# Attention, ternary FFN, differential attention and experts on eight cores: first transfers on two queues, an early feed of zeros, and quarter steps to the differential keys

## The chip, the cores and the metric

One Trainium2 chip with 8 cores (two dies of four). Every core runs the same program on its own data: two cores share one batch element of 1024 tokens, and each ends with its half of the tokens of the last two stages. No data goes from core to core. The metric is the device time in microseconds of the slowest core. All profiles are of one execution.

## What is computed

Float32, batch 4, 1024 tokens, width 128, 16 heads of 8:

```python
x = _layernorm(x + _L0_attn_ref(x, ...))   # 4 pre-norm layers: causal attention with ALiBi, then FFN 128-512-128 (gelu), final norm
x = _layernorm(x + _L0_ffn_ref(x, ...))    # silu(x@w1.T*s)*(x@w2.T*s), gelu(h1), gelu(h2), w3: ternary weights
x = _layernorm(x + _L1_attn_ref(x, ...))   # differential attention: two softmaxes over 8 heads each, x1 - lambda*x2
x = _layernorm(x + _L1_ffn_ref(x, ...))    # 8 experts, gelu(x@w1+b1)@w2+b2, the one of the highest route taken, times its probability
```

## The kernel before

**Tiles and blocks.** The 1024 tokens of a core are 8 tiles of 128, in three blocks: block 0 is tiles 0 to 3, block 1 is tiles 4 and 5, block 2 is tiles 6 and 7. For each layer and block a "side" k does the work around attention (k = 0, 1, 2 are the first projections of blocks 0, 1, 2): `norm` takes the layer norm in steps (`stats` and `moments` on VectorE, `root` on GpSimd as a power of -0.5, then one `norm` a tile on VectorE), `turn2` transposes the result on TensorE (L1334), `copy` brings it from PSUM to `xnT` on ScalarE (L1541), and TensorE projects q and k (L1393) and v (L1404).

**Parts.** Scores need float32 accuracy from bf16 operands. So q and k are each split in three bf16 parts: `part1` (ScalarE, L1572), `rest` (the subtraction, L1826 on VectorE for side 0 and L1183 on GpSimd for the others), `part2` (ScalarE, L1579), `part3` (L1831 or L1189). Each part is then moved by DMA from SBUF to SBUF into the rows of `q_buf` and `k_buf` that the score matmuls read. `Q_PARTS = (0, 0, 0, 1, 2, 1)` and `K_PARTS = (1, 2, 0, 0, 0, 1)` say which part goes to which of six row blocks: part 0 is moved three times, part 1 twice, part 2 once, for q and for k. That is twelve DMAs a side, all issued by SyncE in `load(k, part)` (L889 is the helper `move_part`). `load` waits for the part of both q and k, then issues q's and k's. ScalarE's `part1` of side 2 first waits, in `moved`, until side 1's transfers have landed, since both sides use the same buffers.

**Units.** Attention runs in units: one layer, one block, a team of four heads; 60 in all, four for each block. For a unit TensorE writes scores (L1251, with masks at L1280), VectorE takes maxima (`maxima`, L1692 and L1686) and the maximum of each row (`found`, L1702), GpSimd splits it in two bf16 halves (`split`, L1100 and L1102), TensorE turns it (`turn_max`, L1321), VectorE copies it out (`max_out`, L1717), and SyncE moves it as a row of maxima into `q_buf` (`max_rows`, L1033). Then TensorE writes the turned scores, with the maximum already subtracted by that row (L1264), ScalarE takes exp (L1590), and TensorE multiplies with the values (L1309). GpSimd normalises.

**Order.** A planner (`make_plan`, class `Plan`) holds every task with its engine, its cost in us, what it comes after, and a rank. It runs a list schedule once, at build time: when an engine is free, it takes the ready task of lowest rank, ties by the order in which tasks were added. The result is one fixed order per engine, which the program then follows; on the chip each task waits on semaphores. An engine that waits for a task holds up all tasks behind it, also those that are ready. `landed` tells the planner when x's tiles are there: `at = (3.7, 6.8, 6.8)[a.blk]`. `late` spreads later weights over SyncE from 30 us on. TensorE's score and turned-score matmuls fill the gaps between other items.

**Start.** SyncE issues all first loads in `set_up_loads`: x's first half (L918), weights and rows (L920), the identity (L921), x's second half (L922), constants and the extra rows of q and k. TensorE waits for all memsets and does four matmuls of zeros (L1518).

**Differential keys.** After the ternary FFN of half h (tiles 0 to 3, then 4 to 7), `w3` gives two tiles at a time; `t_scale`, `t_add` and `t_stats` follow. `t_moments`, `t_root` (L1193), `t_norm` (L1870), `p_turn` (L1334), `t_copy` out (L1607), the projection `pk` (L1454) and the splits `pk1` (L1628), `pk_rest` (L1875), `pk2` (L1633), `pk3` (L1880) then go over all four tiles, 512 columns, at once. `keys(h, part)` on SyncE moves the parts. Differential units first work on the keys of half 0, while half 1 is on its way.

## Time and profile before

| | us |
|---|---|
| median of 3 runs (818.59 to 819.09) | 818.95 |
| the profiled execution | 819.64 |
| its span, first to last instruction of core 0, the slowest | 817.8 |
| spans of the eight cores | 809.2 to 817.8 |
| busy on core 0: TensorE / VectorE / ScalarE / GpSimd | 748.0 / 602.7 / 552.6 / 186.3 |

The engines are PE (TensorE matmul), PEld (TensorE weight load, beside PE), DVE (VectorE), ACT (ScalarE), POOL (GpSimd) and SPq (SyncE issuing a DMA). L12 is line 12 of the program. Times of rows count from the span's start. A float32 matmul stands as two records. The granted clock is a share of TensorE's full 2.4 GHz; 0.50 is 1.2 GHz. Names stand as out<-in.

### The profile page before, as it was taken

How to read it: one execution, taken by the hardware profiler on the slowest of the kernel's cores; microseconds unless marked ns; L12 is line 12 of the kernel's file. 1: busy time of each engine (PE TensorE's matmuls, PEld its weight loads, DVE VectorE, ACT ScalarE, POOL GpSimd, SP SyncE). 2: the span in 40 equal slices, each digit the busy share in tenths (PEclk: the TensorE clock that was granted, in tenths of full speed). 3: DMA queues.
4: the chain of work that ended last, by engine and by line, in shares of the span. 5: the costliest groups of instructions: out<-in, count | busy, mean ns of one | idle time of the engine just before them, and what ended most of it. 6: DMA issues, size and time to landing. Idle time of an engine off the chain costs nothing.

```text
span 817.8 us, 22431 instructions; the slowest of 8 cores (809.2 to 817.8 us)
## 1 busy us (share of the span) xinstructions
PE 748.0 (91%) x7840; PEld 424.7 (52%) x7840; DVE 602.7 (74%) x1485; ACT 552.6 (68%) x1063; POOL 186.3 (23%) x307
## 2 busy tenths in 40 slices
PE   4599999999989999999899999988999988997996
PEld 2354465565545555545555545543554433344996
DVE  3789879898987999878899888951053688991433
ACT  2247868979785888987877888794333374778552
POOL 1213123224312231513331421230010011410000
PEclk9769999999999999999999999999999998999999
DMA  5454312010100210010210020020013120000000
GB/s 109 123 149 153 96 28 79 3 45 3 45 2 9 79 36 12 14 32 9 79 45 3 6 66 3 9 80 6 1 52 109 53 60 2 2 3 1 1 7 8
DMA packets 38569, 33.19 MB, mean 41 GB/s; under 512 B 6976, under 2 KB 33600, under 8 KB 38208
## 3 DMA queue, kind: packets, MB, share of 16 engines
q1 hardware_dynamic: 38464, 31.76, 14.1%
q8 instruction: 70, 1.15, 0.6%
q14 instruction: 35, 0.29, 0.1%
HBM read 16.23 MB, written 0.26 MB: 20 GB/s over the span
## 4 chain that ended last, share of the span: by engine, by line
PE 70%; DVE 9%; issue 8%; ACT 7%; SPq 2%; DMA 2%; POOL 1%; POOLq 0%; ACTq 0%; DVEq 0%
PE psum L1309 18%; PE psum L1251 11%; PE psum L1264 9%; PE psum L1430 7%; DVE parts L1692 6%; ACT probs L1590 5%; PE psum L1363 4%; PE psum L1371 4%; PE psum L1280 3%; SPq L889 2%; PE psum L1497 2%; PE psum L1393 2%; PE psum L1506 2%; PE psum L1420 2%; PE psum L1334 2%
## 5 line engine op out<-in xcount | busy, mean ns | idle before, releaser
L1692 DVE TENSOR_REDUCE parts<-psum 128x4 f32<-128x512 f32 (+1 forms) x704 | 402.9, 619 | 66.4 <-PE psum L1251 45.7
L1590 ACT ACTIVATE probs<-psum 128x512 f32<-128x512 f32 (+1 forms) x736 | 377.2, 586 | 110.1 <-PE psum L1264 53.8
L1251 PE MATMUL psum<-k_buf,q_buf 64*128 64x512 bf16 (+3 forms) x896 | 196.4, 344 | 14.5 <-issue 3.5
L1309 PE MATMUL psum<-probs,v_aug 128*18 128x256 f32 (+3 forms) x2816 | 192.0, 387 | 12.1 <-ACT probs L1590 11.2
L1264 PE MATMUL psum<-q_buf,k_buf 64*128 64x256 bf16 (+3 forms) x1408 | 190.5, 275 | 4.8 <-DMA q_buf<-maxT 2.4
L1251 PEld LDWEIGHTS psum<-k_buf,q_buf 64*128 64x128 bf16 x896 | 61.8, 95 | 111.6 <-ACT probs L1590 33.5
L1280 PE MATMUL psum<-eye,later 64*128 64x128 bf16 (+1 forms) x1280 | 114.2, 210 | 0.0
L1309 PEld LDWEIGHTS psum<-probs,v_aug 128*18 128x18 f32 x2816 | 65.1, 97 | 77.6 <-ACT probs L1590 26.8
L1264 PEld LDWEIGHTS psum<-q_buf,k_buf 64*128 64x128 bf16 x1408 | 73.7, 95 | 54.3 <-ACT probs L1590 18.6
L1280 PEld LDWEIGHTS psum<-eye,later 64*128 64x128 bf16 x1280 | 85.5, 97 | 20.9 <-issue 2.8
L1100 POOL CAST max_bf<-neg_max 128x8 bf16<-128x8 f32 (+1 forms) x60 | 11.9, 198 | 269.7 <-DVE neg_max L1702 243.9
L1136 POOL TENSOR_TENSOR o_rec<-o_sum,minus_one 128x16 f32<-128x16 f32 (+1 forms) x15 | 53.7, 3582 | 34.7 <-DVE o_sum L1727 34.5
L1686 DVE TENSOR_REDUCE parts<-psum 128x4 f32<-128x512 f32 (+1 forms) x96 | 54.2, 594 | 6.9 <-PE psum L1280 6.5
L1662 ACT ACTIVATE k_buf<-psum,eb 128x256 f32<-128x256 f32 x64 | 26.6, 471 | 23.9 <-PE psum L1497 22.3
L1371 PE MATMUL psum<-f,hid 128*128 128x128 f32 x256 | 38.7, 298 | 2.6 <-ACT hid L1547 1.2
L1363 PE MATMUL psum<-xnT,f 128*128 128x256 f32 (+1 forms) x96 | 37.3, 489 | 0.2 <-ACT xnT L1541 0.2
L1371 PEld LDWEIGHTS psum<-f,hid 128*128 128x128 f32 x256 | 33.4, 203 | 7.7 <-DVE parts L1692 4.0
L1741 DVE TENSOR_TENSOR x<-xb,psum 128x256 f32<-128x256 f32 (+1 forms) x24 | 12.1, 505 | 27.3 <-PE psum L1371 20.4
L1176 POOL TENSOR_TENSOR rstd<-var_eps,neg_half 128x2 f32<-128x2 f32 (+1 forms) x30 | 24.2, 808 | 28.3 <-DVE var_eps L1769 24.7
L1541 ACT ACTIVATE hid<-psum,lcols 128x256 f32<-128x256 f32 (+1 forms) x48 | 25.5, 551 | 6.3 <-PE psum L1363 5.8
L1430 PE MATMUL psum<-k_buf,th 128*128 128x512 f32 x64 | 29.0, 598 | 0.3 <-ACT k_buf L1617 0.3
L1991 DVE TENSOR_TENSOR xhat<-psum,lrows 128x256 f32<-128x256 f32 x16 | 6.8, 425 | 29.3 <-PE psum L1506 24.2
(167 smaller groups left out, 794.5 us busy)
## 6 DMA issues: line engine op xcount, KB each, us to landing
k_buf<-k_part SPq DMA_DIRECT2D x36, 128.0 KB, 2.4
q_buf<-q_part SPq DMA_DIRECT2D x60, 64.0 KB, 2.0
q_buf<-q_part SPq DMA_DIRECT2D x24, 128.0 KB, 2.4
k_buf<-k_part SPq DMA_DIRECT2D x48, 64.0 KB, 2.1
f<-in_layer_f SPq DMA_DIRECT2D x8, 256.0 KB, 3.6
th<-in_tern_h SPq DMA_DIRECT2D x2, 1024.0 KB, 7.7
f<-in_moe_w SPq DMA_DIRECT2D x8, 256.0 KB, 3.4
th<-in_moe_w SPq DMA_DIRECT2D x8, 256.0 KB, 3.1
```

The costliest lines, as they stand in the source:

```text
L1136: nc.gpsimd.tensor_tensor(o_rec[:, p, 0:nt], sums[:, :, :, HD], minus_one[:, 0:nt, :], ALU.pow).then_inc(A["o_step"], 1)
L1251: mm = nc.tensor.matmul(b[:, col:col + m], queries_of(u)[rows, pair, r * P:(r + 1) * P], k_buf[rows, u.layer % 2, pair, kb * HALF:kb * HAL ...
L1264: mm = nc.tensor.matmul(b[:, col:col + w], k_buf[rows, u.layer % 2, pair, j * P:(j + 1) * P], queries_of(u)[rows, pair, c0:u.W], start=beg ...
L1280: return nc.tensor.matmul(dst, later[rows, turned, part, :], ones, start=False, stop=ends)
L1309: mm = nc.tensor.matmul(bank(PV_BANK)[32 * h:32 * h + SUMS, c0:u.W], v_augs[u.layer % 2][:, j, u.team // 2 * TEAM + h, (HD + 1) * u.part:( ...
L1363: nc.tensor.matmul(dst[:, 0:a.W], f1[:, a.ffn, f * P:(f + 1) * P], turned_of(a), start=True, stop=True)\
L1371: mm = nc.tensor.matmul(dst[:, token_cols(t)], hids[a.chain][:, f, token_cols(t)], f2[:, a.ffn, f, :], start=f == 0, stop=f == FT - 1)
L1430: mm = nc.tensor.matmul(dst, w[:, i, f * P:(f + 1) * P], src(h)[:, i, :], start=i == 0, stop=i == FT - 1)
L1590: nc.scalar.activation(probs[:, at % PROBS, 0:u.seen(i)], b, ACT.Exp).then_inc(A["exp_done"], 1)
L1662: nc.scalar.activation(experts_hidden(b, n)[:, f, :], src, ACT.Gelu_apprx_tanh, bias=eb1[:, n, f:f + 1])\
L1686: taken = nc.vector.tensor_reduce(parts[:, r, h:h + 3:2, c:c + m // P], b[:, 0:2 * m].rearrange("p (h c k) -> p h c k", h=2, k=P), op=ALU. ...
L1692: taken = nc.vector.tensor_reduce(parts[:, r, h, c:c + m // P], b[:, col:col + m].rearrange("p (c k) -> p c k", k=P), op=ALU.max, axis=AX.X)
```

## The change

The first three parts' transfers of a side become tasks of their own for q and for k (`load(k, x, part)`, in the new `move_in`), each waiting only for its own part. Those of side 0's k are issued by ScalarE, behind side 0's second part of k; all others stay on SyncE. Side 2's parts come behind `split` of unit 0 in the planner. The due times of x are 3.9, 10.9, 10.9. TensorE starts with 13 matmuls of zeros as soon as the zeros are set, and does 3 more behind side 0's transposes. From the moments on, the steps to the differential keys go over two tiles at a time, the key transfers still over four; queries, values and own tiles of the second half come behind its last key part. ScalarE does one small exp behind the second half's `pk2`. The planner's costs of transposes (0.22 a tile to 0.03 + 0.11 a tile; 1.25 to 0.47 for the ternary turn), of masks (0.08 a bank to 0.054 a mark) and of loads (0.55 to 0.63 or 0.72 an issue, landing 3.0 to 2.4) change too. Cut to its core:

```diff
-            item(("turn", k), 0.22 * nt, [("normalise", g) for g in sorted({u.stack for u in team})] + behind, ("copy", k, "turn"))
+            item(("turn", k), 0.03 + 0.11 * nt, [("normalise", g) for g in sorted({u.stack for u in team})] + behind, ("copy", k, "turn"))
...
-                at = (3.7, 6.8, 6.8)[a.blk]
+                at = (3.9, 10.9, 10.9)[a.blk]
                 add("SP", ("landed", k), 0.0, (), 0, at=at)
...
-            moved = [("load", a.prev.index, part) for part in range(3)] if behind2 else []
+            moved = [("load", a.prev.index, x, part) for x in "qk" for part in range(3)] if behind2 else []
+            if (l, a.blk) == (0, NBLK - 1):
+                moved.append(("split", 0))
...
             for part in range(3):
-                add("SP", ("load", k, part), 0.55 * (2 * (3 - part) + (part == 0 and l > 0)), [(f"part{part + 1}", k, x) for x in "qk"] + exps, 1, lands=3.0)
+                for x in "qk":
+                    add("ACT" if (k, x) == (0, "k") else "SP", ("load", k, x, part), 0.63 * (3 - part + (part == 0 and l > 0 and x == "q")),
+                        [(f"part{part + 1}", k, x)] + exps + ([("part2", k, x)] if (k, x) == (0, "k") else []), 1, lands=2.4)
...
-                needs = [("load", into[u.layer, blk].index, part) for blk in range(u.blk + 1) for part in range(3)]
+                needs = [("load", into[u.layer, blk].index, x, part) for blk in range(u.blk + 1) for x in "qk" for part in range(3)]
...
+            marks = len(u.diagonals("score", i))
...
-            add("PE", ("score", n, i), 0.012 + cols / 2400 + 0.08 * masked, needs, 9, signals=("ring_full",), takes=True,
+            add("PE", ("score", n, i), 0.012 + cols / 2400 + 0.054 * marks, needs, 9, signals=("ring_full",), takes=True,
...
-        add("DVE", ("t_moments", h), 0.85, [("t_stats", h, t) for t in range(HT)], 1, signals=("t_moments",) * HT + ("t_var",))
-        add("POOL", ("t_root", h), 1.0, [("t_moments", h)], 0, signals=("t_rstd",))
-        for t in range(HT):
-            add("DVE", ("t_norm", h, t), 0.34, [("t_root", h)], 1, signals=("t_xhat",))
-        item(("p_turn", h), 1.25, [("t_norm", h, t) for t in range(HT)], ("t_copy", h, "out"), 1)
-        add("ACT", ("t_copy", h, "out"), act_cost(HALF), [("p_turn", h), ("up", h, FT - 1)], 0, signals=("emptied",),
-            frees=("p_turn", h))
-        was = [("pk3", 0)] if h else []
+        was = [("pk3", 0, i) for i in range(2)] if h else []
         moved = [("keys", 0, part) for part in range(3)] if h else []
-        item(("pk", h), 0.87, [("t_copy", h, "out")], ("pk_rest", h), 1)
-        item(("pq", h), 0.87, [("t_copy", h, "out")], ("pq_out", h), 1)
-        item(("pv", h), 1.2, [("t_copy", h, "out")], ("pv_out", h), 1)
-        add("ACT", ("pk1", h), act_cost(HALF) + 0.09, [("pk", h)] + was + moved, 0, signals=("pk1",))
-        add("DVE", ("pk_rest", h), dve_cost(HALF), [("pk1", h)] + was, 1, signals=("pk_rest",), frees=("pk", h))
-        add("ACT", ("pk2", h), act_cost(HALF) + 0.04, [("pk_rest", h)], 0, signals=("pk2",))
-        add("DVE", ("pk3", h), dve_cost(HALF), [("pk2", h)], 1, signals=("pk3",))
+        for i in range(2):
+            mine = range(2 * i, 2 * i + 2)
+            add("DVE", ("t_moments", h, i), 0.4, [("t_stats", h, t) for t in mine], 1, signals=("t_moments",) * 2 + ("t_var",))
+            add("POOL", ("t_root", h, i), 0.7, [("t_moments", h, i)], 0, signals=("t_rstd",))
+            for t in mine:
+                add("DVE", ("t_norm", h, t), 0.28, [("t_root", h, i)], 1, signals=("t_xhat",))
+            item(("p_turn", h, i), 0.25, [("t_norm", h, t) for t in mine], ("p_copy", h, i), 1)
+            add("ACT", ("p_copy", h, i), act_cost(2 * P), [("p_turn", h, i), ("up", h, FT - 1)], 0, signals=("emptied",),
+                frees=("p_turn", h, i))
+            item(("pk", h, i), 0.44, [("p_copy", h, i)], ("pk_rest", h, i), 1)
+            add("ACT", ("pk1", h, i), act_cost(2 * P) + 0.09, [("pk", h, i)] + was + moved, 0, signals=("pk1",))
+            add("DVE", ("pk_rest", h, i), dve_cost(2 * P), [("pk1", h, i)] + was, 1, signals=("pk_rest",), frees=("pk", h, i))
+            add("ACT", ("pk2", h, i), act_cost(2 * P) + 0.04, [("pk_rest", h, i)], 0, signals=("pk2",))
+            add("DVE", ("pk3", h, i), dve_cost(2 * P), [("pk2", h, i)], 1, signals=("pk3",))
+        copied = [("p_copy", h, i) for i in range(2)]
+        last_keys = [("pk3", h, i) for i in range(2)] if h else []
+        item(("pq", h), 0.87, copied, ("pq_out", h), 1)
+        item(("pv", h), 1.2, copied, ("pv_out", h), 1)
         for part, after in enumerate(("pk1", "pk2", "pk3")):
-            add("SP", ("keys", h, part), 0.55 * (3 - part), [(after, h)] + end, 1, lands=3.0)
-        add("DVE", ("pq_out", h), 3 * dve_cost(HALF // 2) + 0.15, [("pq", h)], 1, signals=("q_step",) * 3, frees=("pq", h))
+            add("SP", ("keys", h, part), 0.72 * (3 - part), [(after, h, i) for i in range(2)] + end, 1, lands=2.4)
+        add("DVE", ("pq_out", h), 3 * dve_cost(HALF // 2) + 0.15, [("pq", h)] + last_keys, 1, signals=("q_step",) * 3, frees=("pq", h))
-        add("DVE", ("own", h), 0.75, [("t_norm", h, t) for t in range(HT)], 6, signals=("own_step",) * 2)
-        add("DVE", ("pv_out", h), 2 * dve_cost(HALF // 2), [("pv", h)] + pv, 2, signals=("pv_out",) * 2, frees=("pv", h))
+        add("DVE", ("own", h), 0.75, [("t_norm", h, t) for t in range(HT)] + last_keys, 6, signals=("own_step",) * 2)
+        add("DVE", ("pv_out", h), 2 * dve_cost(HALF // 2), [("pv", h)] + pv + last_keys, 2, signals=("pv_out",) * 2, frees=("pv", h))
+    add("ACT", ("exp_table",), 0.2, [("pk2", 1, i) for i in range(2)], 0, table="exp")
...
+        def move_in(e, k, x_, part):
+
+            a = sides[k]
+            l, name = a.project, ("part1", "part2", f"part3{int(k == 0)}")[part]
+            task = (f"part{part + 1}", k, x_)
+            if part == 0 and l > 0 and x_ == "q":
+                u = last_of[CAUSAL, l - 1, a.blk]
+                e.wait_ge(A["exp_done"], u.st0 + len(u.st))
+                e.dma_start(q_bufs[a.blk][MAX_ROW::ROW_BLOCKS], q_extra[0, 0, :, :, a.cols]).then_inc(A[f"q_loaded{a.blk}"], 16)
+            e.wait_ge(C[name], value(name, task))
+            if x_ == "q":
+                move_part(e, part, q_parts[a.chain][:, part, 0:a.W], q_bufs[a.blk], Q_PARTS, A[f"q_loaded{a.blk}"])
+            else:
+                move_part(e, part, k_parts[a.chain][:, part, 0:a.W], k_buf[:, l % 2, :, a.cols], K_PARTS, A[f"k_loaded{a.blk}"])
+
...
-                def load(k, part):
-                    a = sides[k]
-                    l, thirds = a.project, f"part3{int(k == 0)}"
-                    if part == 0 and l > 0:
-                        u = last_of[CAUSAL, l - 1, a.blk]
-                        sp.wait_ge(A["exp_done"], u.st0 + len(u.st))
-                        sp.dma_start(q_bufs[a.blk][MAX_ROW::ROW_BLOCKS], q_extra[0, 0, :, :, a.cols])\
-                            .then_inc(A[f"q_loaded{a.blk}"], 16)
-                    if part < 2:
-                        name = ("part1", "part2")[part]
-                        sp.wait_ge(C[name], max(value(name, (name, k, x)) for x in "qk"))
-                    else:
-                        sp.wait_ge(C[thirds], max(value(thirds, ("part3", k, x)) for x in "qk"))
-                    move_part(sp, part, q_parts[a.chain][:, part, 0:a.W], q_bufs[a.blk], Q_PARTS, A[f"q_loaded{a.blk}"])
-                    move_part(sp, part, k_parts[a.chain][:, part, 0:a.W], k_buf[:, l % 2, :, a.cols], K_PARTS,
-                              A[f"k_loaded{a.blk}"])
+                def load(k, x_, part):
+                    move_in(sp, k, x_, part)
...
-                    sp.wait_ge(R[name], value(name, (name, h)))
+                    sp.wait_ge(R[name], max(value(name, (name, h, i)) for i in range(2)))
...
+                def tern_root(h, i):
+                    g.wait_ge(N["t_var"], value("t_var", ("t_moments", h, i)))
+                    nc.gpsimd.tensor_tensor(rstd[:, quarter_tiles(h, i)], var_eps[:, quarter_tiles(h, i)], neg_half[:, 0:2], ALU.pow)\
                         .then_inc(N["t_rstd"], 1)
...
+                def keep_busy(n):
+
+                    for t in range(n):
+                        nc.tensor.matmul(bank(PV_BANK)[:, token_cols(t)], zeros[:, :], zeros[:, :], start=True, stop=True)
...
                     turn_tiles(dst, xhat[:, a.own, :])
+                    if k == 0:
+                        keep_busy(3)
...
+                def turn_projected(h, i):
+                    dst = into_bank(("p_turn", h, i))
+                    pe.wait_ge(N["t_xhat"], max(value("t_xhat", ("t_norm", h, t)) for t in range(2 * i, 2 * i + 2)))
+                    turn_tiles(dst, x[:, quarter_tiles(h, i), :])
+
+                def differential_keys(h, i):
+                    dst = into_bank(("pk", h, i))
+                    pe.wait_ge(C["emptied"], value("emptied", ("p_copy", h, i)))
+                    nc.tensor.matmul(dst[:, 0:2 * P], dwi[:, D:2 * D], xnT[:, quarter_cols(h, i)], start=True, stop=True).then_inc(C["full"], 1)
+
+                def differential_queries(h):
+                    dst = into_bank(("pq", h))
+                    pe.wait_ge(C["emptied"], max(value("emptied", ("p_copy", h, i)) for i in range(2)))
+                    nc.tensor.matmul(dst, dwi[:, 0:D], xnT[:, tern_cols(h)], start=True, stop=True).then_inc(C["full"], 1)
...
+                pe.wait_ge(S0["memset"], 2)
+                keep_busy(13)
                 pe.wait_ge(S0["memset"], MEMSETS)
-                for t in range(4):
-                    nc.tensor.matmul(bank(PV_BANK)[:, token_cols(t)], zeros[:, :], zeros[:, :], start=True, stop=True)
...
+                def projected_copy(h, i):
+                    e.wait_ge(C["full"], max(value("full", item) for item in (("p_turn", h, i), ("up", h, FT - 1))))
+                    nc.scalar.activation(xnT[:, quarter_cols(h, i)], bank_of(("p_turn", h, i))[:, 0:2 * P], ACT.Identity)\
+                        .then_inc(C["emptied"], 1)
...
+                def pk1(h, i):
+                    mine = slice(2 * P * i, 2 * P * (i + 1))
                     if h:
-                        e.wait_ge(R["pk3"], value("pk3", ("pk3", 0)))
+                        e.wait_ge(R["pk3"], max(value("pk3", ("pk3", 0, n)) for n in range(2)))
                         e.wait_ge(R["keys0"], MOVED)
                     else:
                         moved(into[LAYERS - 1, 0])
-                    e.wait_ge(C["full"], value("full", ("pk", h)))
-                    nc.scalar.activation(k_part[:, 0, :], bank_of(("pk", h)), ACT.Identity, bias=tcols[:, T_BK:T_BK + 1])\
+                    e.wait_ge(C["full"], value("full", ("pk", h, i)))
+                    nc.scalar.activation(k_part[:, 0, mine], bank_of(("pk", h, i))[:, 0:2 * P], ACT.Identity, bias=tcols[:, T_BK:T_BK + 1])\
                         .then_inc(R["pk1"], 1)
...
+                def exp_table():
+
+                    nc.scalar.activation(lam_exp[:, 0, :], neg_half[:, 0:HEADS // 2], ACT.Exp)
```

## Rows read from the trace of the kernel before

**Rows 1.** The page: busy us, share of the span and instructions of each engine.

```profile
PE 748.0 (91%) x7840; PEld 424.7 (52%) x7840; DVE 602.7 (74%) x1485; ACT 552.6 (68%) x1063; POOL 186.3 (23%) x307
```

**Rows 2.** Spans and mean granted clock of three cores.

```profile
core 0: 817.8 us, clock 0.973
core 1: 810.6 us, clock 0.975
...
core 4: 814.9 us, clock 0.973
```

**Rows 3.** Timeline, core 0, 0 to 31 us: start, duration, engine, line, count, idle before.

```profile
0.90 0.20 POOL L931 MEMSET zeros<- 128x128 f32 x1
...
3.00 2.07 PE L1518 MATMUL psum<-zeros 128*128 128x128 f32 x8 [3.00 <-POOL rank L938]
...
5.76 1.01 POOL L1176 TENSOR_TENSOR rstd<-var_eps,neg_half 128x4 f32<-128x4 f32 x1 [2.83 <-DVE var_eps L1769]
...
11.16 1.10 DVE L1776 TENSOR_SCALAR xhat<-x,mv,rstd 128x128 f32<-128x128 f32 x4
...
12.41 1.09 PE L1334 MATMUL psum<-ident,xhat 128*128 128x128 f32 x4 [7.34 <-DVE xhat L1776]
...
13.60 0.78 ACT L1541 ACTIVATE xnT<-psum,lcols 128x512 f32<-128x512 f32 x1 [11.36 <-PE psum L1334]
...
14.52 3.75 PE L1393 MATMUL psum<-xnT,wi 128*128 128x512 f32 x4 [1.02 <-ACT xnT L1541]
...
21.36 0.63 ACT L1579 ACTIVATE k_part<-k 128x512 bf16<-128x512 f32 x1 [0.55 <-DVE k L1826]
...
26.77 0.61 SPq L889 DMA_DIRECT2D k_buf<-k_part  x1
...
30.10 0.61 PE L1251 MATMUL psum<-k_buf,q_buf 64*128 64x512 bf16 x2
```

**Rows 4.** Timeline, core 0, 37 to 45 us.

```profile
37.69 0.21 DVE L1702 TENSOR_REDUCE neg_max<-parts 128x16 f32<-128x64 f32 x1
...
38.51 0.42 ACT L1572 ACTIVATE q_part<-q 128x256 bf16<-128x256 f32 x1 [8.63 <-DMA k_buf<-k_part]
...
40.24 0.20 POOL L1100 CAST max_bf<-neg_max 128x16 bf16<-128x16 f32 x1
...
44.91 0.61 PE L1264 MATMUL psum<-q_buf,k_buf 64*128 64x512 bf16 x2 [1.59 <-DMA q_buf<-maxT]
```

**Rows 5.** Timeline, core 1, 27 to 41 us.

```profile
27.68 0.61 PE L1251 MATMUL psum<-k_buf,q_buf 64*128 64x512 bf16 x2
...
35.27 0.21 DVE L1702 TENSOR_REDUCE neg_max<-parts 128x16 f32<-128x64 f32 x1
...
37.19 0.20 DVE L1717 COPY maxT<-psum 32x128 bf16<-32x128 bf16 x1
...
40.19 0.61 PE L1264 MATMUL psum<-q_buf,k_buf 64*128 64x512 bf16 x2 [1.38 <-DMA q_buf<-maxT]
```

**Rows 6.** Timeline, core 4, its first scores.

```profile
27.20 0.61 PE L1251 MATMUL psum<-k_buf,q_buf 64*128 64x512 bf16 x2
```

**Rows 7.** Chain that ended last, core 0, 0 to 45 us: start, duration, what.

```profile
3.07 7.85 DMA x<-in_x
...
43.05 1.77 DMA q_buf<-maxT
```

**Rows 8.** Busy time, TensorE clock, DMA share and GB/s of one stretch, core 0.

```profile
26.00:28.00 2.00, 1.14 (x4) 0.87 (x5) 0.00 (x0) 0.56 (x1) 0.45 (x1) 0.65 0.75 203
```

**Rows 9.** Timeline, core 0, 643 to 676 us.

```profile
653.71 1.02 POOL L1193 TENSOR_TENSOR rstd<-var_eps,neg_half 128x4 f32<-128x4 f32 x1 [5.19 <-DVE var_eps L1865]
...
659.90 1.12 PE L1454 MATMUL psum<-xnT,dwi 128*128 128x512 f32 x2
...
670.52 5.57 DVE L1692 TENSOR_REDUCE parts<-psum 128x4 f32<-128x512 f32 x9 [3.54 <-PE psum L1251]
```

**Rows 10.** Waits of TensorE over the span: total us, times, longest.

```profile
PE psum L1264 <- DMA q_buf<-maxT: 2.4, 2, 1.6
```

92 lines of the change are left out of this document (42 added, 50 removed).

## The prediction, made before the change was run

> **What bounds the kernel now.** I read the engines' table first, then the spans of the cores, the timeline of the first 45 us on three cores, the chain that ended last, and the timeline of the differential keys. TensorE (PE) is busy 748.0 of 817.8 us [rows 1]. It has some 70 us to give, so I looked for where it idles, and the timeline shows it at the start: core 0's first matmul of attention is at 30.10. The eight cores run one program with one order, yet differ, and that is a free experiment. Core 1 ends 7.2 us before core 0 [rows 2]. Its first scores (the L1251 matmuls) start at 27.68 and its first turned scores (L1264) at 40.19, against 30.10 and 44.91 [rows 3, 4, 5]. From the first turned score to the end core 0 takes 772.9 us and core 1 770.4. So what is lost before the first turned score is not made up later, and what is won there should reach the end. Core 4 is the sharper case: its first score is the earliest of the three, 27.20 [rows 6], but it needs 787.7 us from there, as core 0 does (787.7), while core 1 needs 782.9. The reader is to see that two things are wrong at the start: a late first score, and, on cores 0 and 4, a second stall just after it.
>
> **The change part by part.** *Order of the first steps.* The planner thinks that x's second half (blocks 1 and 2) is there at 6.8 us; the chain shows it landing at 10.93 (3.07 + 7.85) [rows 7]. VectorE (DVE) has block 1's statistics queued ahead of block 0's four norms, so these start at 11.16 although GpSimd had their rstd at 6.77 (5.76 + 1.01) [rows 3]. With the due time of 10.9, block 0's norms come first in the planner's order. They then start at about 6.85 and end at 7.95; TensorE's transposes follow 0.15 later, as now, at 8.1: 4.3 us earlier. No work covers this wait now.
>
> *TensorE fed zeros.* Four zero matmuls take 2.07 us now, 0.52 each [rows 3]. Thirteen take 6.7 us at that pace. They start once the memset of the zeros is done, at 1.10 (0.90 + 0.20) and no longer with the last memset at 3.00, so they end at 7.9 or, once the clock has risen, earlier, and delay nothing. What they buy is pace: block 0's q and k projections take 3.75 us [rows 3], two matmuls of 512 columns. A pair of records of the same shape takes 1.12 us at 660 us, so two matmuls about 1.95 [rows 9]. The granted clock column calls both stretches 1.00, but the durations are a factor of two apart, and I trust the durations: the early ones ran at 1.2 GHz. Gain 1.8 us there and 0.4 on the transposes. The bound from the other side is nothing, where the clock has not risen by 8 us. The three more zero matmuls behind block 0's transposes (0.8 us at the fast pace) lie beside ScalarE's copy of 0.78 us and its hand-overs, 1.02 in all; at the slow pace they would cost 0.6 us.
>
> So: transposes 8.1 to 8.75, copy to 9.65, q and k from 9.8 to 11.7. ScalarE then makes the copy of k, the first parts of q and k and the second of q (four passes over 512 columns, 0.63 each by the row of such a pass, to 14.3) and, behind DVE's rest of k, the second part of k, which ends at 15.2 by my count (now at 21.99) [rows 3]. The change since the copy is 6.8 us.
>
> *Two queues.* Block 0's parts are 12 transfers, issued one by one on SyncE (SP), each 0.61 + 0.04 us [rows 3], and none before both first parts are there. The last is issued at 26.77 and the first score starts 3.33 later. In the change q's six go on SP, each as its own part is ready, and k's six on ScalarE's (ACT's) queue behind k's second part: 15.2 + 3.9 = 19.1 for the six. Behind them on ACT stand block 1's copy, k copy and splits. The planner puts tasks of rank 0 ahead of a load of rank 1; by hand I find four of them between the loads, 0.42 [rows 4] to 0.6 us each, 1.9 in all. The last issue then starts at about 20.3 and the first score at 23.6, 6.5 us earlier. No row has a DMA issued by ACT: its price is taken from SP, with twice that as the upper bound (+3.9 us). The lower bound is no task in between, 21.7. With everything on SP but q and k apart, 12 issues from 13 us would give 23.5: the second queue itself is worth 0 to 2 us, not more.
> The DMA engines are busy 0.75 of the time at 203 GB/s in the stretch where SP issues without a pause [rows 8]. The Trainium skill, page "DMA: Bandwidth & Descriptors", section "Issuing engines are not separate DMA queues", speaks against this part: transfers from several engines run on the same 16 DMA engines, and only issue time is saved, usually small beside the transfer. By that rule alone (nothing won by the second queue) the first score would be at 23.5 by the count with one queue and the time still 807; the row leaves the two queues together at most a quarter more than SP's rate.
>
> *Third block's parts behind the first split.* Unit 0's maximum is found at 37.90 on core 0, but GpSimd splits it only at 40.24 [rows 4]. It stands behind block 2's two subtractions, which wait for ScalarE's first part of block 2, and this for the landing of block 1's transfers at 38.4 [rows 4]. Then SP has block 2's transfers ahead of the row of maxima, which goes at 43.05 and lands 1.77 later [rows 7]. In the change the split comes first. On core 1 it is not delayed, and the maxima are out of PSUM 1.9 us after the find (35.48 to 37.39) [rows 5]. The row of maxima goes at the find + 1.9; first turned score 1.87 later. Here core 0 gains 3.3 us more (9.7 - 6.5). Block 2's transfers go later against the split; what covers that is three more units of block 0 and four of block 1. ACT's parts of block 2 now stand nearer to the first exponentials, 0.4 us each.
>
> The first turned score: 23.6 + 7.8 (first score to find, as now) + 1.9 + 1.9 = 35.2 instead of 44.91.
>
> *Quarter steps to the differential keys.* Now the root of four tiles takes 1.02 us, four norms about 1.1, the key projection 1.12, then three ACT and two DVE passes over 512 columns [rows 3, 9]. With two tiles last in line each shrinks (ACT 0.63 to 0.42 [rows 3, 4], matmul by 0.56, norms by 0.55, the root by some 0.3, the rest by 0.2 each): 2.5 us in all. DVE idles 3.54 us for these keys before 670.52 [rows 9]. After that DVE is the busier engine, so a gain of 0 to 2.7 us; I take 1.5. The price is 1.2 us more fixed cost on ACT and on DVE, in a stretch where ACT has room. The extra exp of eight elements costs 0.2 us on ACT. The copies to q, x_own and v now wait for the last keys; they are needed later than the keys.
>
> *Planner's prices.* Transposes and masks get other prices, so the order of 748 us of TensorE work changes in detail. Nothing in the trace prices that. I take 0, with 4.8 us either way as a bound, the difference between cores 0 and 1 from first score to end under one order.
>
> **Sum.** From core 0: 35.2 + 772.9 - 1.5 = 806.6. From core 1: 23.6 + 782.9 - 0.9 (its row of maxima still waited for SP) - 1.5 = 804.1. The slowest core counts, so I stay nearer the first: a span of 805.9. The profiled execution took 819.64 us for a span of 817.8, 1.84 around it, and the median is 818.95, so 0.69 less: 807.0 us.
>
> **The rivals.** *ACT's queue is dear* (0.12): an issue there takes twice 0.65 us and holds block 1's tasks up: +3.9, 811 us. For it: ACT has a chain of its own work; against: SP's steady 0.61. *The start is given back in the middle* (0.14): the new order wastes 4.8 us and the keys give nothing: 813.5. For it: core 4, early and still long. Against: in its case the loss has a visible cause, the late split. *More is won* (0.05): no tasks between the loads, keys 2.7, and core 1's rest: 802.5. *It does not do what it says* (0.03): stats of block 1 stay ahead of the norms and the clock has fallen again; only the split remains, and it moves under 1 us: 818.5. *Slower* (0.04): the new order makes the turned scores wait for the rows of maxima. Now TensorE waits 2.4 us for them in all, over 60 units [rows 10]. With q's and k's loads as separate tasks, SP can slip a load of 1.9 us ahead of such a row. It decides from about 12 us of such waits, 0.2 us a unit, where the gain is gone; a load of 1.9 us ahead of the row in 8 units costs 15 us and gives 822.
>
> **How the numbers follow.** The forecast has 0.62, with 803.5 to 811 as its own range (first score at 21.7 to 25.5, keys 0 to 2.7). Faster: 0.62 + 0.12 + 0.14 + 0.05 = 0.93; same 0.03; slower 0.04. A change under 0.2% (1.6 us) cannot be told from none. The range of 8 in 10 is 802 to 814: it takes in the dear queue and the given-back start.
>
> **What would show it.** Right: the first norms at 6.9 us, q and k projections in some 2 us, first score at 21.7 to 25.5, the split of unit 0 within 0.5 us of its find, first turned score at 33 to 38 on all cores, DVE's wait ahead of the second keys' scores under 2 us, and a rest of about 770 us behind the first turned score. Wrong: an ACT issue longer than 0.7 us, block 2 waited for by TensorE, a granted clock at half for more than the 20 us after the first score, or a rest above 775.

## The result and the profile after

The changed kernel takes 811.5 us (median of 811.26, 811.48 and 811.68) against 818.95 for the kernel before in the same session: ratio 0.991, 95% interval 0.9893 to 0.9927, 7.5 us less. The expectations of the experiments below reckon with 811.6 and 7.4. The forecast was 807.0, in a range of 802 to 814. Executions in which the chip held a die at a lower clock are left out here and below, and of such executions only the cores at the full clock enter the means over cores, which leaves e5 and e6 with spans of cores but no time of their own.

From the page of the changed kernel: engines' busy time, then the DMA queues, of which q10 is ScalarE's and new.

```profile
PE 749.6 (93%) x7868; PEld 426.5 (53%) x7868; DVE 599.8 (74%) x1491; ACT 551.9 (68%) x1070; POOL 187.0 (23%) x309
...
q1 hardware_dynamic: 37600, 30.97, 14.6%
...
q10 hardware_dynamic: 864, 0.79, 0.4%
```

Spans and granted clock of its cores:

```profile
core 0: 807.4 us, clock 0.978
core 1: 805.7 us, clock 0.978
core 2: 809.7 us, clock 0.974
...
core 4: 804.7 us, clock 0.980
```

Core 0 gained 10.4 us, core 1 only 4.9 [rows 2]. The slowest is now core 2. The mean of the eight spans went from 812.6 to 807.2.

Timeline of core 0, 0 to 36 us (start, duration, engine, line, idle before), to be laid beside [rows 3, 4]. Rows 3 leave out the row just ahead of the first score of before, at 30.10:

```profile
29.11 1.06 PE L1404 MATMUL psum<-wi,xnT 128*128 128x128 f32 x4
```

The changed kernel:

```profile
1.16 5.91 PE L1238 MATMUL psum<-zeros 128*128 128x128 f32 x26 [1.16 <-POOL minus_one L956]
...
6.92 1.11 DVE L1814 TENSOR_SCALAR xhat<-x,mv,rstd 128x128 f32<-128x128 f32 x4 [1.20 <-POOL rstd L1192]
...
8.18 0.63 PE L1355 MATMUL psum<-ident,xhat 128*128 128x128 f32 x4 [1.11 <-DVE xhat L1814]
...
14.49 2.11 ACTq L898 DMA_DIRECT2D k_buf<-k_part  x3
...
16.84 1.20 ACTq L898 DMA_DIRECT2D k_buf<-k_part  x2
...
20.06 0.54 ACTq L898 DMA_DIRECT2D k_buf<-k_part  x1
...
22.12 1.10 PE L1416 MATMUL psum<-xnT,wi 128*128 128x256 f32 x4 [1.33 <-ACT xnT L1566]
...
23.06 0.61 PE L1427 MATMUL psum<-wi,xnT 128*128 128x128 f32 x4
...
23.60 0.39 PE L1272 MATMUL psum<-k_buf,q_buf 64*128 64x512 bf16 x2
...
30.95 0.21 DVE L1740 TENSOR_REDUCE neg_max<-parts 128x16 f32<-128x64 f32 x1
31.22 0.21 POOL L1116 CAST max_bf<-neg_max 128x16 bf16<-128x16 f32 x1 [8.19 <-DVE neg_max L1740]
...
33.09 0.65 SPq L1049 DMA_DIRECT2D q_buf<-maxT  x1
...
35.86 0.61 PE L1285 MATMUL psum<-q_buf,k_buf 64*128 64x512 bf16 x2 [0.70 <-DVE parts L1730]
```

The norms start at 6.92, the first score at 23.60, the split stands 0.06 us behind its find, and the first turned score is at 35.86, 9.05 us earlier than before. From there to the end core 0 takes 771.5 us. But core 0 was the kernel before's worst case. Core 2 of the changed kernel:

```profile
9.63 1.95 PE L1416 MATMUL psum<-xnT,wi 128*128 128x512 f32 x4 [0.36 <-ACT xnT L1566]
...
22.01 2.04 PE L1416 MATMUL psum<-xnT,wi 128*128 128x256 f32 x4 [1.33 <-ACT xnT L1566]
23.85 1.06 PE L1427 MATMUL psum<-wi,xnT 128*128 128x128 f32 x4
24.84 0.61 PE L1272 MATMUL psum<-k_buf,q_buf 64*128 64x512 bf16 x2
```

On every core of both kernels the first score stands in TensorE's order behind the third block's q, k and v projections, and it starts without idle time as these end: it waits for them, and not for the transfers of the first block's parts. In this execution the q and k pair of the changed kernel takes 1.10 us on cores 0, 3, 4 and 7, and on cores 1, 2, 5 and 6 it takes 2.04 to 2.05, with a granted clock of 0.50 from 20 to 25 us. The first score comes at 23.4 to 24.6 on the former, at 24.8 to 25.4 on the latter. Over all cores the first score went from 28.8 to 24.5 on the mean, the first turned score from 42.1 to 36.9, and what follows it from 770.5 to 770.3: nothing in the remaining 770 us shows the quarter steps.

Between 60 and 550 us the granted clock of the kernel before falls to half once or twice on most cores, for about 3.4 us each time. Core 0, busy time of the engines, TensorE's clock, DMA share and GB/s, first of the kernel before, then of the kernel of e7 below:

```profile
105.00:110.00 5.00, 4.88 (x36) 4.56 (x37) 2.68 (x7) 2.52 (x5) 1.95 (x1) 0.66 0.07 22
245.00:250.00 5.00, 5.00 (x42) 3.85 (x41) 2.97 (x7) 0.89 (x3) 0.13 (x1) 0.66 0.02 3
```

```profile
105.00:110.00 5.00, 5.00 (x76) 3.29 (x72) 4.78 (x15) 2.73 (x6) 1.28 (x1) 1.00 0.01 3
245.00:250.00 5.00, 4.59 (x68) 2.48 (x60) 4.19 (x9) 3.86 (x9) 0.73 (x1) 1.00 0.00 0
```

At half the clock, 3.4 us lose 1.7 us of TensorE's work. Cores 0 and 4 of the kernel before, which have the two longest spans [rows 2], are the two with two such stretches. Over its cores the loss is 1.9 us on the mean; in the changed kernel it is 0.2.

### The profile page after: what moved, and what is told of

It reads as the page before. It is cut to its first block, busy times and chain, and to the rows that moved or that the text cites. A ratio compares the mean times of both kernels' runs of the same rounds, so it can differ in the third digit from the quotient of the medians.

```text
span 809.7 us, 22490 instructions; the slowest of 8 cores (804.7 to 809.7 us)
## 1 busy us (share of the span) xinstructions
PE 749.6 (93%) x7868; PEld 426.5 (53%) x7868; DVE 599.8 (74%) x1491; ACT 551.9 (68%) x1070; POOL 187.0 (23%) x309
## 4 chain that ended last, share of the span: by engine, by line
PE 73%; ACT 9%; issue 8%; DVE 8%; DMA 1%; SPq 0%; POOL 0%; ACTq 0%; POOLq 0%; DVEq 0%
PE psum L1330 19%; PE psum L1272 12%; PE psum L1285 9%; PE psum L1453 7%; ACT probs L1615 6%; DVE parts L1730 5%; PE psum L1392 4%; PE psum L1384 4%; PE psum L1301 4%; PE psum L1355 2%; PE psum L1416 2%; PE psum L1522 2%; PE psum L1531 2%; PE psum L1443 2%; PE psum L1350 1%
## 5 line engine op out<-in xcount | busy, mean ns | idle before, releaser
L1272 PE MATMUL psum<-k_buf,q_buf 64*128 64x512 bf16 (+3 forms) x896 | 192.8, 342 | 14.9 <-ACT probs L1615 5.1
L1330 PE MATMUL psum<-probs,v_aug 128*18 128x256 f32 (+3 forms) x2816 | 192.7, 387 | 10.4 <-ACT probs L1615 8.9
L1285 PE MATMUL psum<-q_buf,k_buf 64*128 64x256 bf16 (+3 forms) x1408 | 187.1, 274 | 4.8 <-ACT probs L1615 1.6
L1272 PEld LDWEIGHTS psum<-k_buf,q_buf 64*128 64x128 bf16 x896 | 62.1, 95 | 108.8 <-issue 34.5
L1301 PE MATMUL psum<-eye,later 64*128 64x64 bf16 (+1 forms) x1280 | 114.5, 208 | 0.0
L1285 PEld LDWEIGHTS psum<-q_buf,k_buf 64*128 64x128 bf16 x1408 | 72.0, 94 | 58.0 <-ACT probs L1615 26.1
L1152 POOL TENSOR_TENSOR o_rec<-o_sum,minus_one 128x16 f32<-128x16 f32 (+1 forms) x15 | 53.8, 3586 | 37.7 <-DVE o_sum L1765 37.5
L1392 PE MATMUL psum<-f,hid 128*128 128x128 f32 x256 | 36.8, 287 | 2.8 <-ACT hid L1572 2.3
L1384 PE MATMUL psum<-xnT,f 128*128 128x256 f32 (+1 forms) x96 | 36.6, 489 | 0.1
L1392 PEld LDWEIGHTS psum<-f,hid 128*128 128x128 f32 x256 | 31.1, 191 | 8.1 <-DVE parts L1730 3.7
L1192 POOL TENSOR_TENSOR rstd<-var_eps,neg_half 128x2 f32<-128x2 f32 (+1 forms) x30 | 24.2, 808 | 37.2 <-DVE var_eps L1807 37.1
```

The costliest lines, as they stand in the source:

```text
L1152: nc.gpsimd.tensor_tensor(o_rec[:, p, 0:nt], sums[:, :, :, HD], minus_one[:, 0:nt, :], ALU.pow).then_inc(A["o_step"], 1)
L1272: mm = nc.tensor.matmul(b[:, col:col + m], queries_of(u)[rows, pair, r * P:(r + 1) * P], k_buf[rows, u.layer % 2, pair, kb * HALF:kb * HAL ...
L1285: mm = nc.tensor.matmul(b[:, col:col + w], k_buf[rows, u.layer % 2, pair, j * P:(j + 1) * P], queries_of(u)[rows, pair, c0:u.W], start=beg ...
L1301: return nc.tensor.matmul(dst, later[rows, turned, part, :], ones, start=False, stop=ends)
L1330: mm = nc.tensor.matmul(bank(PV_BANK)[32 * h:32 * h + SUMS, c0:u.W], v_augs[u.layer % 2][:, j, u.team // 2 * TEAM + h, (HD + 1) * u.part:( ...
L1384: nc.tensor.matmul(dst[:, 0:a.W], f1[:, a.ffn, f * P:(f + 1) * P], turned_of(a), start=True, stop=True)\
```

## The experiments

Since a few us matter, each kernel is also given the mean span of its cores over all its executions, with a standard error that takes each core of each execution as independent. The kernel before has 812.1 (beside e1 to e4), 812.4 (beside e5 to e8) and 811.8 (beside e9 to e12), each ±0.35, so a comparison between sessions carries up to 0.6 us more. The changed kernel has 807.05 ± 0.32, and 806.8 ± 0.4 in the session of e5 to e8. The time of a program is that of its slowest core, some 3 to 5 us above. The three stages in the table, from the profiled execution of each kernel as a mean of its cores, are bounded by ScalarE's first Exp over scores, its first gate activation behind the causal layers (Silu) and the end. The changed kernel and e5 are one program, and e7 and e9 have one order in the causal layers: their stages differ by 0.5 to 0.8 us.

| kernel | first Exp | to first gate | to the end | mean span, all executions |
|---|---|---|---|---|
| before | 42.9 | 509.3 | 260.4 | 812.1 |
| changed | 37.6 | 507.1 | 262.4 | 807.05 |
| e1 four zeros | 39.9 | 506.1 | 261.4 | 808.2 |
| e2 halves back | 37.7 | 506.9 | 263.2 | 806.8 |
| e3 k on SyncE | 37.7 | 506.1 | 262.4 | 805.8 |
| e4 third not held | 37.3 | 507.4 | 262.0 | 807.0 |
| e5 changed again | 37.7 | 506.6 | 261.8 | 806.8 |
| e6 arrival times only | 40.8 | 509.4 | 260.3 | 809.5 |
| e7 new start only | 37.5 | 504.7 | 260.7 | 803.1 |
| e8 prices only | 42.2 | 514.3 | 262.2 | 817.8 |
| e9 start and quarters | 37.7 | 503.9 | 261.0 | 802.55 |
| e10 start, k on SyncE | 37.9 | 504.2 | 260.1 | 802.2 |
| e11 start and mask prices | 36.0 | 508.4 | 261.5 | 805.2 |
| e12 one nanosecond | 37.5 | 505.0 | 260.5 | 803.75 |

**e1, four zeros.**

```diff
-pe.wait_ge(S0["memset"], 2)
-keep_busy(13)
 pe.wait_ge(S0["memset"], MEMSETS)
+keep_busy(4)
...
-                    if k == 0:
-                        keep_busy(3)
```

> The changed kernel with the 4 zero matmuls of before in place of the 13 ahead and the 3 behind the first transposes; every engine's order of work is otherwise the changed kernel's. Theory A (the prediction's sum holds for this term): the first block's q and k projections take 3.75 us each again instead of 1.95, the first score comes 3.6 us later and the kernel takes 811.6 + 3.6 = about 815. Theory B (the first score waits for the third block's projections and its SyncE loads, not for TensorE's pace at 9 us): the first score comes 0 to 1.5 us later and the kernel takes 811.5 to 813.

Measured: 811.8 us, ratio 0.9931 [0.9913, 0.9948]. TensorE on core 0:

```profile
3.00 2.08 PE L1536 MATMUL psum<-zeros 128*128 128x128 f32 x8 [3.00 <-POOL rank L962]
7.50 1.09 PE L1350 MATMUL psum<-ident,xhat 128*128 128x128 f32 x4 [2.43 <-DVE xhat L1807]
9.61 3.75 PE L1409 MATMUL psum<-xnT,wi 128*128 128x512 f32 x4 [1.02 <-ACT xnT L1559]
```

The pace is gone. The first score comes 2.3 us later on the mean of the cores (26.8 against 24.5): between the two theories. But A's 3.6 us took the 3.75 us of the pair for the time of each of its two matmuls; the prediction's own term was 1.8 + 0.4 = 2.2 us, and that is what the first score shows. The time lies in B's range, and the mean span rises by only 1.2 ± 0.4 us: about half of the 2.2 reaches the end.

**e2, halves back.** All of the quarter steps undone, among them

```diff
-        for i in range(2):
-            mine = range(2 * i, 2 * i + 2)
-            add("DVE", ("t_moments", h, i), 0.4, [("t_stats", h, t) for t in mine], 1, signals=("t_moments",) * 2 + ("t_var",))
+        add("DVE", ("t_moments", h), 0.85, [("t_stats", h, t) for t in range(HT)], 1, signals=("t_moments",) * HT + ("t_var",))
...
-    add("ACT", ("exp_table",), 0.2, [("pk2", 1, i) for i in range(2)], 0, table="exp")
```

> The changed kernel with the norm, transposes and splits of the differential keys in steps of a half again (and no load of the Exp table by hand); the order of work is the changed kernel's up to the last tenth. Theory A (the prediction): the quarter steps are worth 1.5 us, so 811.6 + 1.5 = 813.1, with VectorE's idle time ahead of the scores of the second half's keys back at 3.5 us. Theory B (the time won there is waited for elsewhere, since the rest after the first turned score is 770.3 against 770.5 us on the mean of the cores): 811.3 to 812.0.

Measured: 810.6 us (of two executions), ratio 0.9918 [0.9897, 0.9939], mean span 806.8 ± 0.25: no loss without the quarter steps. A is out in this order of work; the time itself is just under B's range.

**e3, k on SyncE.** After the plan is made:

```diff
+        for part in range(3):
+            plan.order["ACT"].remove(("load", 0, "k", part))
+            plan.order["SP"].insert(plan.order["SP"].index(("load", 0, "q", part)) + 1, ("load", 0, "k", part))
```

> The changed kernel, and its order on every engine, with the six k transfers of the first block issued by SyncE, each part behind q's, instead of by ScalarE. Theory A (the prediction: the second queue is worth 0 to 2 us): first score up to 1 us later, 811.6 to 813.6. Theory B (with both queues issuing, landings take 3.5 to 4.1 us instead of 2.4, so the second queue wins nothing, and ScalarE's 3.9 us of issuing fall away): first score within 0.3 us or earlier, 810.8 to 811.8.

Measured: 810.2 us, ratio 0.9908 [0.9891, 0.9924], mean span 805.8 ± 0.2, 1.2 less than the changed kernel. The first score is at 24.6 on the mean, 0.1 later, and again starts without idle time behind the third block's projections on every core. DMA issues of 12 to 26 us on core 0 (KB each, median us to landing), first of the changed kernel, then of this one:

```profile
q_buf<-q_part SPq DMA_DIRECT2D x6, 128.0 KB, 2.6
k_buf<-k_part ACTq DMA_DIRECT2D x6, 128.0 KB, 3.4
```

```profile
q_buf<-q_part SPq DMA_DIRECT2D x6, 128.0 KB, 2.9
k_buf<-k_part SPq DMA_DIRECT2D x6, 128.0 KB, 2.8
```

B holds in kind (its range was 810.8 to 811.8): the second queue wins nothing. Over the eight cores q's and k's transfers take 2.9 and 3.4 us to land with two queues and 2.5 and 2.5 with one, and in 12 to 20 us the DMA engines are busy 0.87 of the time at 204 GB/s against 0.73 at 187 (core 0 alone: 0.90 at 211 and 0.84 at 200). So two queues move somewhat more, though each transfer lands later, but the first score does not wait for these transfers. Why the span is shorter with one queue is not shown; against e5 the gain is 1.0 us, and each against the kernel before in its own session 0.6 ± 0.6.

**e4, third block not held.**

```diff
-            if (l, a.blk) == (0, NBLK - 1):
-                moved.append(("split", 0))
```

> The changed kernel with the third block's first parts no longer behind the first split (one entry of the planner's list taken out); the order differs only around 30 us. Theory A (the prediction, which gave 3.3 us between the first find and the first turned score to this and to the room it makes): the split comes behind GpSimd's work on the third block again, 1 to 3 us after the find, and the first turned score 2 to 3 us later: 813.5 to 815. Theory B (GpSimd is done with the third block's parts by the time of the find now, and TensorE's order is what delays the first turned score): within 0.7 us of 811.6.

Measured: 811.0 us, ratio 0.9933 [0.9908, 0.9957], mean span 807.0 ± 0.25. GpSimd on core 7, where the find is early (30.84):

```profile
31.91 0.67 POOL L1197 TENSOR_TENSOR k<-k,k_part 128x256 f32<-128x256 f32 x1
32.52 0.20 POOL L1114 CAST max_bf<-neg_max 128x16 bf16<-128x16 f32 x1
```

There the split is 1.7 us behind the start of the find; on cores 0, 1, 2, 4 and 5 it is 0.27, as on all cores of the changed kernel. The first turned score comes no later (36.6 against 36.9). B holds: block 1's transfers land earlier now, so GpSimd has most of block 2's parts behind it by the find, and holding them back wins nothing that can be measured.

**e5, the changed kernel again.**

> The changed kernel itself, beside the three below on the same chip, so that their times are read against it and not only against the kernel before. Theory A and B alike: 0.991 of the kernel before, 7.4 us less; mean span of the cores 807 us, first turned score at 36.9 us on the mean of the cores.

It has no time of its own (see above). Its 16 cores have a mean span of 806.8 ± 0.4, against 807.05 in the first session: the changed kernel repeats to the error.

**e6, arrival times only.**

```diff
-                at = (3.7, 6.8, 6.8)[a.blk]
+                at = (3.9, 10.9, 10.9)[a.blk]
```

> The kernel before with one edit, the planned arrival of x at 3.9, 10.9 and 10.9 us instead of 3.7, 6.8 and 6.8: the first norms no longer stand behind the later blocks' statistics; TensorE's and SyncE's orders are those of before. Theory A (the prediction's sum, where the norms give 4.3 us and TensorE's zeros the rest): first score 4.3 us earlier than before, 819 - 4.3 = 814.7. Theory B (the first score hangs on the third block's chain on TensorE and on SyncE's issuing, which the norms of the first block don't move as much): first score 1 to 3 us earlier, 816 to 818.

24 core spans give 809.45 ± 0.45, 3.0 less than before in the same session. The norms start at 6.4 to 6.9 us, but the first score only 2.0 us earlier (26.7 on the mean of all eight cores): B. TensorE's order is that of before, and here the start's gain does go to the end: first turned score 2.5 us earlier, stages behind the first Exp unchanged (509.4 and 260.3).

**e7, the new start only.** The kernel before with the arrival times, the zeros, q's and k's transfers as tasks of their own (k's on ScalarE, price 0.63 each) and the third block held; halves and old prices stay.

> The kernel before with the whole new start (arrival times, zeros, transfers on two queues with their new prices, the third block's parts behind the first split) but with the old prices of turns and masks and the keys in halves. Theory A (the prediction: prices 0, quarter steps 1.5 us): 811.6 + 1.5 = 813.1. Theory B (the start gives all of the 7.4 us, prices and quarter steps nothing): 811.6 within 0.7 us. Theory C (the new prices re-order the middle for the better and cover for a start that gives less): 814 or more.

Measured: 808.0 us (of two executions), ratio 0.9881 [0.9857, 0.9904], mean span 803.1 ± 0.4: faster than the changed kernel by 3.9 us on the mean (3.7 against e5, in the same session) and below all three theories. The spans of the profiled execution:

```profile
core 0: 803.5 us, clock 0.979
core 1: 800.5 us, clock 0.981
core 2: 807.1 us, clock 0.975
```

The first Exp is where it is in the changed kernel, 37.5. The rest is in the causal layers, 504.7 us against 509.3 before and 507.1 in the changed kernel, and behind them, 260.7 against 262.4. Part of the gain over the kernel before is the clock: the stretches at half the clock between 60 and 550 us cost 0.5 us a core here, 1.9 before and 2.1 in e6.

**e8, prices only.** The eleven lines of turns and masks, such as

```diff
-add("PE", ("turn_out", g), 0.22 * u.nt, [("evac", g)], 2, signals=("ring_full",), takes=True)
+add("PE", ("turn_out", g), 0.03 + 0.11 * u.nt, [("evac", g)], 2, signals=("ring_full",), takes=True)
...
-add("PE", ("score", n, i), 0.012 + cols / 2400 + 0.08 * masked, needs, 9, signals=("ring_full",), takes=True,
+add("PE", ("score", n, i), 0.012 + cols / 2400 + 0.054 * marks, needs, 9, signals=("ring_full",), takes=True,
```

> The kernel before with the new prices of turns and masks alone (eleven lines of the planner): no instruction is added or taken away, the order changes from about 30 us on. Theory A (prices 0): 819 within 1 us. Theory B (an order made from other prices is worth some us in either direction): more than 1.5 us away from 819, with the mean span of the cores moved as much.

Measured: 825.5 us, ratio 1.0087 [1.0059, 1.0114], mean span 817.8 ± 0.7: 5.4 us more than before in the same session, with no instruction added. B. The first Exp is even 0.7 us earlier; the causal layers take 5.0 us longer, what follows 1.8. The 5.0 us are no waiting: in the causal layers TensorE is busy for 491.5 us instead of 485.1 and idle for 22.8 instead of 24.2. Stretches at half the clock make up 0.9 us of it (2.8 against 1.9).

**e9, new start and quarter steps, old prices.**

> The changed kernel with the old prices of turns and masks, that is the new start and the quarter steps; against the run of the new start alone the order differs only from the differential projections on. Theory A (the new prices cost about 4 us, the quarter steps are worth nothing): 808 to 809, mean span of the cores 803 as with the start alone. Theory B (the prediction's 1.5 us of the quarter steps exist, and the order that the new prices make hides them): 806.5, mean span 801.5. Theory C (the changed kernel's loss is the quarter steps' and not the prices'): 811 or more.

Measured: 806.1 us, ratio 0.9870 [0.9838, 0.9902], mean span 802.55 ± 0.3. Against the changed kernel, which has the new prices on top, 4.5 us less (3.7 if each is taken against the kernel before in its own session): C is out, and the order from the new prices is what costs. The mean span lies between A's 803 and B's 801.5, nearer A; the time is nearer B's 806.5. Against e7 the quarter steps bring 0.55 ± 0.5 us, and nothing once the sessions' difference of 0.6 is taken off: not told from nothing. TensorE's waits on core 0 (total us, times, longest), the changed kernel first, then this one:

```profile
PE psum L1330 <- ACT probs L1615: 8.9, 18, 1.2
PE psum L1272 <- ACT probs L1615: 5.1, 13, 0.9
...
PE psum L1272 <- DVE parts L1730: 3.7, 11, 0.8
```

```profile
PE psum L1330 <- ACT probs L1615: 11.3, 20, 1.1
...
PE psum L1272 <- DVE parts L1730: 5.2, 14, 1.2
...
PE psum L1272 <- ACT probs L1615: 1.5, 5, 0.4
```

The order made from the new prices has scores (L1272) behind exponentials for 5.1 us instead of 1.5, and gives part of that back at the values and the maxima. Over 40 to 540 us on the mean of the cores, TensorE's listed waits on ScalarE are 11.6 us against 8.0, all its listed waits 19.0 against 17.7: this accounts for about 1 us of the 3.2 that the causal layers differ by. For the other 2 us TensorE is busy, 483.9 us against 481.9, with the same work.

**e10, new start with k on SyncE.** The edit of e3 on e7.

> The new start with old prices and halves, in its own order on every engine, with the first block's k transfers issued by SyncE. Theory A (the second queue is worth 0 to 2 us): 808 to 810. Theory B (it is worth nothing or costs up to 1.2 us, as the mean span of 805.8 against 807.0 says beside the changed kernel): 806.8 to 808, mean span 802 to 803.

Measured: 806.2 us, ratio 0.9871 [0.9834, 0.9909], mean span 802.2 ± 0.25, 0.9 ± 0.5 below e7, but only 0.3 when each is taken against the kernel before in its own session. The mean span is in B's range, the time below both: the second queue wins nothing here either, and that it costs something is not told from nothing. With e9 it is the best of all kernels here: 0.987 of the kernel before against 0.991.

**e11, start and mask prices.** The two `0.08 * masked` of e7 become `0.054 * marks`.

> The new start with the new prices of the masks but the old ones of turns. Theory A (the price of the masks is what costs, since it is charged with every score of a diagonal): mean span of the cores 806 to 807, time 811. Theory B (the turns' price is what costs): 803, time 808. Theory C (any re-ordering moves the time by some us and no price is to blame): anything from 800 to 809, unlike either.

Measured: 809.4 us, ratio 0.9907 [0.9875, 0.9939], mean span 805.2 ± 0.3. Between A and B (C allows it, as it would nearly anything): the masks' price alone costs 2.1 us (2.7 by sessions), about half, and the turns' another 1.6 (e2, with both, has 806.8). The first Exp is 1.5 us earlier than in e7, the causal layers 3.7 longer. Here TensorE waits less than in e7 (all listed waits over 40 to 540 us 16.4 us against 17.8, on ScalarE 5.8 against 8.1), and is busy in the causal layers for 486.9 us instead of 482.6. Waits for exponentials are not what the new prices cost in this kernel.

**e12, one nanosecond.** The two `0.012 +` of scores and turned scores in e7 become `0.013 +`.

> The new start with one meaningless edit, a price of 0.013 instead of 0.012 us in the planner's constant of scores: one nanosecond, which leaves a fifth of TensorE's order in other places from about 150 us on. Theory A (orders differ in time because of what the prices say): mean span of the cores 803 within 0.7 us. Theory B (the list order is a lottery worth several us): more than 1.5 us away from 803.

Measured: 808.6 us, ratio 0.9901 [0.9864, 0.9937], mean span 803.75 ± 0.3: 0.75 above 803, just past A's bound of 0.7 and short of B's 1.5. It is 0.65 ± 0.5 above e7, 1.25 when each is taken against the kernel before in its own session, and 1.2 above e9, which has the order of e7 in the causal layers and was run beside it. So an edit without meaning may well move the time by 1 us. One such edit is no sample of all orders; the masks' prices in e11 are another 1.4 ± 0.4 above it.

## Why the prediction was right in sum, and where it missed

The time fell inside the range, 4.5 us above the forecast, for reasons that partly cancel.

**The norms and the clock: right on the spot.** Norms at 6.92 on core 0 (forecast 6.85), the q and k pair 1.95 us on core 2 (forecast 1.95). What the faster pace is worth at the first score was right too: 1.8 + 0.4 us in the sum, 2.3 by e1. But only 1.2 of it reaches the end, where the sum carried it all through.

**The first score: the right number on core 0, by the wrong path.** 23.60 as forecast, 6.5 us earlier; the mean of the cores moved by 4.3. I summed ScalarE's k transfers and 3.33 us from the last issue to the score. But in both kernels, on every core, the score starts without idle time behind the third block's projections (rows 29.11 and 23.06 above); what passes between the last issue and the score is their work and not a wait for a landing. The sum has no term for these projections. That both ways give 23.6 on core 0 is luck, and also on core 0 alone: four of the cores run the projections at half the granted clock and come out at 24.8 to 25.4. The norms' "4.3 us" alone gave 2.0 (e6). The page "DMA: Bandwidth & Descriptors" of the Trainium skill (section "Issuing engines are not separate DMA queues") was the better guide to the second queue: first score 24.5 with it and 24.6 without (e3), and 0.3 to 1.2 us less in the span without it (e3 and e10, by the comparison taken). My bound for it was 0 to 2 us of gain, of which only the 0 is left. An issue on ScalarE itself takes 0.54 to 0.70 us, so that rival was not the case.

**The split: forecast too large.** I gave 3.3 us (9.7 - 6.5 is 3.2) on core 0 to the split standing first and to the row of maxima. On core 0 the find to the first turned score shrank by 2.3 us (7.2 to 4.9); on core 1, which had no late split, by nothing (4.9 and 4.9). And holding the third block back is not what did it (e4); that the earlier landings did is the reading that is left, from the rows of e4. I put 1.87 us between the row's issue and the turned score; on core 0 it is 2.77, because TensorE's next scores wait for VectorE to free their banks first.

**From core 0 to the slowest core.** 9.05 us came off core 0's first turned score and 771.5 followed, 807.4 us of span against my 805.9. But taking the slowest core before as the base took its own bad luck for the program's: core 0 had, beside its late split, two stretches at half the clock later on (3.4 us of work lost, 1.9 on the mean), which the sum did not see. The rival's core 4, early and still long, had two as well. In this execution the slowest are now cores 2 and 5, at 809.7 and 808.9; both have the late first score, but so have cores 1 and 6 at 805.7 and 806.3. On the mean the start gives 5.2 us.

**The quarter steps: 1.5 us forecast, 0.2 us lost to 0.6 won.** VectorE's wait ahead of the second keys' scores did shrink:

```profile
660.04 5.47 DVE L1730 TENSOR_REDUCE parts<-psum 128x4 f32<-128x512 f32 x9 [1.50 <-PE psum L1272]
```

1.50 us where it was 3.54 [rows 9] on core 0, and under 2 as forecast on six cores; on cores 5 and 7 it is 2.6. But the span does not have it (e2 and e9). Where these 2 us are given back, the runs don't show.

**The planner's prices: 0 forecast, 4 to 5 us of loss.** This is the term that failed most. On the kernel before they cost 5.4 us (e8), on the new start 3.7 to 4.5 (changed kernel against e9) or 3.7 (e2 against e7), inside my ±4.8 or just beyond, but on the mean, where I had 0. Unseen too was a gain: the new start brought 4.7 us in the causal layers (e6: 509.4; e7: 504.7). Stretches at half the clock are 1.6 us of it (2.1 against 0.5). The rest may be TensorE's new order, or that q's and k's transfers no longer wait for each other in all four layers; no run separates the two. My sum had neither the loss nor the gain, and together they nearly cancel: that the range held is in part luck. The rival "the start is given back in the middle" (4.8 us, 813.5) named the size and the place; it is what happens to the new start once the prices are added. Why orders from these prices are worse is not settled. The stages show where. In e8 and e11 all of it, and in the changed kernel 2 of 3.2 us, is time in which TensorE counts as busy with the same matmuls, and not waiting; which of them take longer, or overlap less, the runs don't show. Nor do they show that the prices and not chance are to blame: the one edit without meaning moved the mean span by 0.65 to 1.25 us, and the prices by 3.7 to 5.4, from one sample of the former.

## What to carry to other kernels

Where a program is a list made by a planner, an edit of its prices is an edit of the whole kernel: measure it apart from the change that it comes with, against a version with the old prices, since it can hide half of what the rest wins. Read the start on all cores and forecast from their mean before the slowest one, as the slowest before is not the slowest after. Before summing a path of transfers, look whether the engine idles ahead of the work that needs them: here it did not, and the second queue did not help. Read the granted clock in stretches over the whole span too, since it differs from core to core: of the 5.2 us by which the slowest core before stood above the mean, such stretches account for 1.5.

## What the runs showed of the hardware

Under one program and one order, TensorE's granted clock at 20 to 25 us was 0.50 on four cores and 0.83 to 0.90 on the other four, with 1.33 or 1.34 us of idle time just ahead of the projections on all eight: the same matmuls took 2.04 and 1.10 us. So the start spreads the cores by 2 us (first scores 23.4 to 25.4). Before, the pair took 2.04 to 2.05 on all eight.

With both queues issuing, k's transfers of 128 KB took 3.4 us to land and q's 2.9 on the mean of eight cores, against 2.5 and 2.5 from one queue, and the rate of the DMA engines in 12 to 20 us rose from 187 to 204 GB/s.

While TensorE was busy for 4.88 and 5.00 of 5 us on core 0 of the kernel before, its granted clock was 0.66 in each stretch: half the clock for about 3.4 us, at 105 and again at 245 us. Of the eight cores one had no such stretch between 60 and 550 us, five had one and two had two.
